# Zero tile per expert, marks behind the scores, weight maxima on odd steps, early first pairs, sums by VectorE alone

**Profile.** One profiled execution on the slowest core, in us unless ns is written; L12 is line 12 of the kernel. 1 busy time (PEld: TensorE's weight loads), 2 busy tenths in 40 slices (PEclk: granted clock), 3 DMA queues, 4 the chain that ended last, 5 costly groups with the idle time before them and its releaser, 6 DMA issues.

```text
span 945.2 us, 26594 instructions
## 1 busy us (share of the span) xinstructions
PE 606.5 (64%) x7097; PEld 492.4 (52%) x7097; DVE 749.0 (79%) x2245; ACT 569.6 (60%) x1468; POOL 588.0 (62%) x618
## 2 busy tenths in 40 slices
PE   3666665766566771103999999999999999600000
PEld 2555554555445661003887778788878788400000
DVE  7688888788888878631888888888888888569998
ACT  5876776877678773422777777777777777400000
POOL 3026777676766677860677777677777777733342
PEclk9855555555565555555999999999999999855555
DMA  9536565655555336994777777777777777399995
GB/s 268 147 93 202 196 189 174 201 186 180 185 175 174 108 120 201 309 285 120 214 226 226 228 223 226 209 227 221 227 229 225 215 226 223 121 356 355 345 340 207
DMA packets 137822, 202.76 MB, mean 215 GB/s; under 512 B 50576, under 2 KB 114064, under 8 KB 133584
## 3 DMA queue, kind: packets, MB, share of 16 engines
q1 hardware_dynamic: 106960, 119.24, 43.9%
q0 software_dynamic: 26112, 77.63, 22.1%
q10 hardware_dynamic: 4608, 4.20, 1.3%
HBM read 114.07 MB, written 86.93 MB: 213 GB/s over the span
## 4 chain that ended last, share of the span: by engine, by line
PE 37%; DVE 12%; issue 2%; DMA 1%; POOL 1%; ACT 1%; DVEq 0%; SPq 0%; ACTq 0%; POOLq 0%
PE gu_ps L1032 18%; PE y_ps L1053 9%; PE xT_ps L1021 6%; DVE yv L1174 4%; PE hT_ps L1043 3%; DVE xs L1181 3%; DVE yv L1177 2%; DVE ysum L1179 2%; DMA yl<-ytab 1%; POOL ytab L1191 0%; DVE yb L1154 0%; DVE hf L1139 0%; ACT hb L1091 0%; DVE xT L1121 0%; DMA ytab<-yb,ids 0%
## 5 line engine op out<-in xcount | busy, mean ns | idle before, releaser
L1191 POOL DMA_INDIRECT ytab<-yb,ids x288 | 278.8, 968 | 125.3 <-issue 79.4
L949 POOL DMA_INDIRECT xg<-xrow,slots x256 | 257.1, 1004 | 148.6 <-issue 71.9
L1032 PE MATMUL gu_ps<-wgu,xT 128*128 x1728 | 192.1, 248 | 7.2 <-DVE xT L1121 0.9
L1032 PEld LDWEIGHTS gu_ps<-wgu,xT 128*128 128x128 f16 x1728 | 128.9, 97 | 66.9 <-issue 44.6
L522 ACT ACTIVATE pr<-sc,nmax 128x64 f32<-128x64 f32 x512 | 125.3, 340 | 2.2 <-DVE nmax L646 2.1
L1021 PE MATMUL xT_ps<-identh,xt 128*128 128x128 f16 x1152 | 88.7, 220 | 57.9 <-DMA xt<-xg 57.9
L1053 PE MATMUL y_ps<-wdn,hT 96*128 x864 | 118.1, 272 | 0.1
L1091 ACT ACTIVATE hb<-hf,wfac 128x192 f16<-128x192 f32 x144 | 65.5, 455 | 67.7 <-DVE hf L1139 67.7
L1021 PEld LDWEIGHTS xT_ps<-identh,xt 128*128 128x128 f16 x1152 | 74.9, 99 | 58.7 <-DMA xt<-xg 58.7
L1078 ACT ACTIVATE xT<-xT_ps 128x512 f16<-128x512 f16 x144 | 85.9, 597 | 30.1 <-PE xT_ps L1021 27.0
L1154 DVE COPY yb<-y_ps 128x512 f32<-128x512 f32 x144 | 98.4, 684 | 0.8 <-PE y_ps L1053 0.8
(11 more groups left out here) (174 smaller groups left out, 1058.5 us busy)
## 6 DMA issues: line engine op xcount, KB each, us to landing
xt<-xg SPq DMA_DIRECT2D x288, 152.0 KB
yl<-ytab SPq DMA_DIRECT2D x32, 1024.0 KB, 7.3
cdup<-in_ctx_dram SPq DMA_DIRECT2D x64, 128.0 KB, 3.8
stage<-in_L_ffn_w_gate_dram SPq DMA_DIRECT2D x16, 384.0 KB, 3.8
stage<-in_L_ffn_w_up_dram SPq DMA_DIRECT2D x16, 384.0 KB, 3.7
stage<-in_L_ffn_w_down_dram SPq DMA_DIRECT2D x16, 384.0 KB, 5.0
xg<-zrow SPq DMA_DIRECT2D x33, 152.0 KB, 3.2
ytab<-yb,ids POOLq DMA_INDIRECT x288
```

The costliest lines, as they stand in the source:

```text
L949: nc.gpsimd.indirect_dma_start(xg, bass.IndirectOffsetOnAxis(ap=slots[b][:, j % 2, c:c + 1], axis=0), xrow[:, j % XR, :], None).then_inc(s ...
L1032: last = nc.tensor.matmul(gu_ps[b][:, t * GU:(t + 1) * GU], xT[b][:, t, src + half, :], wgu[:, part, half, bass.ds(at, GU)], start=(i == 0 ...
L1191: nc.gpsimd.indirect_dma_start(ytab_all, bass.IndirectOffsetOnAxis(ap=ids[q % RI][:, t:t + 1], axis=0), yb[r][:, t, :], None).then_inc(yb_ ...
```

**Timings so far.**

| | us |
|---|---|
| median of 3 runs | 948.98 (945.57 to 949.6) |
| profiled execution, its own time | 947.05 |
| its span | 945.2 |
| first indirect write to `xg` issued | 62.39 |
| last indirect write to `xg` issued | 421.42 |
| first load of a row tile on its queue | 435.2 |
| first / last indirect write to `ytab` issued | 451.69 / 825.50 |
| first load of the sums on its queue | 827.97 |
| VectorE / GpSimd / TensorE busy | 749.0 / 588.0 / 606.5 |

**Computes.**

```python
x = x + tanh(g_xattn) * mha(layernorm(x), ctx, ctx)
probs = softmax(layernorm(x) @ gate_w); w, sel = top_k(probs, 8); w /= w.sum(-1)
# each of the 4096 * 8 pairs (token, expert) that fits the capacity of its expert:
y = (silu(xg @ w_gate[e]) * (xg @ w_up[e])) @ w_down[e]
x = x + tanh(g_ffn) * sum over the 8 pairs of w * y
```

**Patch.** Six things. (1) Each expert's part of `xg` begins with a tile of zeros, written during the steps 4 to 19; a list's last, part-filled tile is read from up to 127 rows earlier, so that it ends at the last real row. Before, the 128 rows behind each expert's last row were zeroed, by 32 writes of 152 KB after the counts were known. (2) In the steps, TensorE turns the marks behind the values and the scores, and counts places at the step's end; ScalarE copies the marks behind the exponentials; the first group is gated, picked and weighed earlier. (3) The weight maxima go two to each odd step from 5 to 27, not one to every step; their reduction by GpSimd comes after tile 25, not 21; 4 pieces are split within the steps (8 before) and 20 after them. (4) Two small operations fewer in each group's norm and counts. (5) TensorE takes the hidden rows and results of the first two pairs at once, and not one pair later; Silu is called once at the end of the first block. (6) The first add of the sums covers all eight rows on VectorE; GpSimd adds nothing.

```diff
-    ETILES = T // P + 1
+    ETILES = T // P + 2
...
-                    sp.wait_ge(list_step, 1)
-                    for e in range(E):
-                        row = nc.sync.value_load(pad_list[0:1, e:e + 1], min_val=0, max_val=E * EROWS - P)
-                        sp.dma_start(zeros_to(bass.ds(row, P)), zrow[:, :]).then_inc(pads_out, 16)
+                        if k >= 4 and zeroed < E:
+                            for e in range(zeroed, min(E, zeroed + 2)):
+                                sp.dma_start(xg[e * EROWS:e * EROWS + P, :].rearrange("(a b) r -> a (b r)", a=ZROWS), zrow[:, :]
+                                             ).then_inc(zeros_out, 16)
...
 # TensorE, step k
+                        if late == 0:
+                            places(0)
                         if has(k - 1):
                             turn_exp(k - 1, 0)
                             turn_exp(k - 1, 1)
-                        if late is not None:
-                            turn_marks(late)
+                        if g == 0:
+                            turn_x(0)
                         if has(k - 1):
                             values(k - 1)
-                        if late is not None:
-                            places(late)
+                        if g == 0:
+                            gate(0)
                         if has(k + 1):
                             scores(k + 1)
+                        if g == 0:
+                            turn_marks(0)
+                        if late:
+                            turn_marks(late)
...
                         if has(k + 2):
                             turn_qk(k + 2)
...
+                        if late:
+                            places(late)
...
 # ScalarE, step k: exps(k), features(g), marks(late), spread_values, queries, keys, gate_exps(late)
...
-            MAX_AT, SCALES_AT = 1, 30
-            SPLIT_OF = {31: range(0, 1), 32: range(1, 3), 33: range(3, 5), 34: range(5, 8)}
-            SPLIT_LAST = range(8, 3 * NWP)
+            MAX_OF = {5 + 2 * i: range(2 * i, 2 * i + 2) for i in range(3 * NWP // 2)}
+            MAX_LAST, SHARED_AFTER, SCALES_AT = 27, 25, NT + 1
+            SPLIT_OF = {NT + 1: range(0, 2), NT + 2: range(2, 4)}
+            SPLIT_LAST = range(4, 3 * NWP)
...
 # TensorE, pair q
-                        if q + 1 < PAIRS:
+                        if q + 1 < PAIRS and q not in (1, 2):
                             turn_rows(q + 1)
                         if 0 <= q - 1 < PAIRS:
                             turn_hidden(q - 1)
-                        if 0 <= q - 2 < PAIRS:
+                        if q in (1, 2):
+                            turn_rows(q + 1)
+                        if 1 <= q <= 2:
+                            down(q - 1, e[q - 1])
+                        elif 2 <= q - 2 < PAIRS:
                             down(q - 2, e[q - 2])
...
 # VectorE, sums of tile t
-                        nc.vector.tensor_tensor(yv[:, :, :], yl[b][:, 4:6, :], yl[b][:, 6:8, :], ALU.add).then_inc(sum_step, 1)
+                        nc.vector.tensor_tensor(yv[:, :, :], yl[b][:, 0:4, :], yl[b][:, 4:8, :], ALU.add).then_inc(sum_step, 1)
                         dve.wait_ge(sum_step, 3 * t + 1)
-                        dve.wait_ge(half_done, t + 1)
-                        nc.vector.tensor_tensor(yv[:, :, :], yv[:, :, :], yg[t % 2][:, :, :], ALU.add).then_inc(sum_step, 1)
+                        nc.vector.tensor_tensor(yv[:, 0:2, :], yv[:, 0:2, :], yv[:, 2:4, :], ALU.add).then_inc(sum_step, 1)
...
-                        nc.gpsimd.tensor_tensor(yg[t % 2][:, :, :], yl[b][:, 0:2, :], yl[b][:, 2:4, :], ALU.add
-                                                ).then_inc(half_done, 1)
```

More of the change, by code:

```diff
@@ L182, in build @@
             la, lm, lb = (sc[0][0:E, :, :].rearrange("e h s -> e (h s)")[:, i * NL:(i + 1) * NL] for i in range(3))
-            lv, lr_left = (sc[1][0:E, :, :].rearrange("e h s -> e (h s)")[:, i * NL:(i + 1) * NL] for i in range(2))
-            nf = sbuf(phase, "nf", [E, 1], F32)
+            lv, lt, ll = (sc[1][0:E, :, :].rearrange("e h s -> e (h s)")[:, i * NL:(i + 1) * NL] for i in range(3))
+            nm = sbuf(phase, "nm", [E, 1], F32)
+            n1 = sbuf(phase, "n1", [E, 1], F32)
             le = sbuf(phase, "le", [1, NL], F32)
@@ L277, in weight_pieces @@
             def weight_pieces(k):
-                return range(k - MAX_AT, k - MAX_AT + 1) if MAX_AT <= k < MAX_AT + 3 * NWP else ()
+                return MAX_OF.get(k, ())
             def split_pieces(k):
@@ L311, in _ @@
                                      ).then_inc(small_in, 16)
+                    natural(2)
                     doubled(1)
-                    natural(2)
+                    natural(3)
                     doubled(2)
-                    for i in range(2, len(LOADS)):
-                        load_x(i)
+                    load_x(2)
+                    natural(4)
+                    doubled(3)
                     for n in range(RINGW):
@@ L319, in _ @@
                     loaded = RINGW
-                    def zeros_to(row):
-                        return xg[row, :].rearrange("(a b) r -> a (b r)", a=ZROWS)
                     sp.wait_ge(pad_set, 1)
-                    sp.dma_start(zeros_to(slice(E * EROWS, E * EROWS + P)), zrow[:, :]).then_inc(spare_out, 16)
+                    zeroed = 0
                     for k in range(STEPS):
-                        natural(k + 3)
-                        doubled(k + 3)
-                        taken = len(range(0, max(0, min(k - MAX_AT, 3 * NWP)))) + sum(len(SPLIT_OF.get(i, ())) for i in range(k))
+                        natural(k + 5)
+                        if k:
+                            doubled(k + 3)
+                        for i in range(3, len(LOADS)):
+                            if k == 2 * i - 5:
+                                load_x(i)
+                        taken = sum(len(MAX_OF.get(i, ())) + len(SPLIT_OF.get(i, ())) for i in range(k))
                         while loaded < min(6 * NWP, taken + RINGW):
@@ L432, in places @@
                                 nc.tensor.matmul(pos_ps[:, t, :], onesb[:, :], mk[:, 0, :], start=False, stop=False)
-                            last = nc.tensor.matmul(pos_ps[:, t, :], onesb[:, :], cum_run[:, :], start=False, stop=True)
+                            for h in range(2):
+                                last = nc.tensor.matmul(pos_ps[:, t, :], onesb[:, :], cum_run[:, h, :], start=False, stop=(h == 1))
                         last.then_inc(place_done, 1)
@@ L459, in _ @@
                             turn_qk(k + 2)
-                        if g is not None:
+                        if g:
                             gate(g)
+                        if late:
+                            places(late)
                     pe.wait_ge(weigh_step, WEIGH * NG)
-                    nc.tensor.matmul(n_ps, cum_run[:, :], onesb[:, 0:1], start=True, stop=True)
-                    nc.tensor.matmul(nrow_ps, onesb[:, 0:1], cum_run[:, :], start=True, stop=True).then_inc(n_done, 1)
+                    for t in range(2):
+                        last = nc.tensor.matmul(n_ps, cum_run[:, t, :], onesb[:, 0:1], start=(t == 0), stop=(t == 1))
+                    last.then_inc(n_done, 1)
                     pe.wait_ge(list_step, 6)
                     nc.tensor.matmul(s0_ps, tri[0:E, 0:E], cb[:, :], start=True, stop=True).then_inc(s0_done, 1)
-                    pe.wait_ge(list_step, 12)
-                    nc.tensor.matmul(rows_ps, onesf[:, 0:1], lb, start=True, stop=True)
+                    pe.wait_ge(list_step, 14)
+                    nc.tensor.matmul(rows_ps, scale128[:, :], lb, start=True, stop=False)
+                    nc.tensor.matmul(rows_ps, onesf[:, 0:1], lt, start=False, stop=True)
                     nc.tensor.matmul(exps_ps, onesf[:, 0:1], lv, start=True, stop=True)
-                    pe.wait_ge(list_step, 13)
-                    nc.tensor.matmul(left_ps, onesf[:, :], lr_left, start=True, stop=True).then_inc(sums_done, 1)
+                    nc.tensor.matmul(left_ps, onesf[:, :], ll, start=True, stop=True).then_inc(sums_done, 1)
                 @block.scalar
@@ L575, in _ @@
                         g, late = GROUP_OF.get(k), GROUP_OF.get(k - 1)
+                        if late == 0:
+                            marks(0)
                         if has(k - 1):
@@ L578, in _ @@
                             turned_exp(k - 1, 1)
-                        if late is not None:
-                            marks(late)
+                        if g == 0:
+                            features(0)
                         if has(k):
                             exps(k)
-                        if late is not None:
-                            gate_exps(late)
-                        if g is not None:
+                        if g:
                             features(g)
+                        if late:
+                            marks(late)
```

(81 more changed lines are left out.)

83 lines of the change are left out of this document (40 added, 43 removed).

**Predicted.** The first block was taken to end with GpSimd's 256 indirect writes, the second near TensorE's and GpSimd's limits, the sums with DMA. 949 - 26 (first block) - 1 (second) - 9 (sums) = 913 us, range 897 to 931.

**Outcome.** The kernel now needs 2.3% less time.

The changed kernel took 925.91 us (median; 924.01 to 927.08), the kernel before 948.51 beside it: a ratio of 0.9765, 95% interval 0.9736 to 0.9793. The profiled span fell from 945.2 to 924.8 us. The row "row tiles load" has the start of the first load itself (435.94); the 435.2 in the profile before is the step that reads its row number.

| | before | after | gained |
|---|---|---|---|
| first write to `xg` begins | 62.39 | 65.21 | -2.8 |
| last write to `xg` ends | 422.38 | 410.93 | 11.5 |
| row tiles load (on the queue) | 435.94 | 420.07 | 15.9 |
| from there to the first load of the sums | 392.03 | 400.51 | -8.5 |
| from there to the end of the span | 117.2 | 104.2 | 13.0 |

What follows compares the result with a forecast made beforehand.

Steps and rivals of the forecast that it cites:

- the main cause: First block: marks turned behind the scores end VectorE's 2.35 us wait per group, giving back 16 of 21 us.
- The sums: Sums at the kernel's end: VectorE alone about 3.0 us a tile, DMA then limits at 3.05 to 3.3; 9 us less.
- The first group weighed earlier: Start of the first block: weighing the first group earlier starts GpSimd about 6 us sooner.
- The zero writes leaving the busy end of the first block: First block's tail: the 32 zero writes leave it, taking off about 6 of its 9 us excess.
- The first expert pairs: Second block: taking the first pairs early starts GpSimd's writes sooner but holds TensorE; 1 us gained.
- Twenty late pieces of weight and not 16: First block, behind the last step: 20 pieces of weight follow instead of 16, priced at 2 us lost.
- The way to a slower end that the forecast named: First block: copied marks cost VectorE 3 us in each of 16 groups, late weights 10, sums save 9; about 990, unlikely.

**Why the prediction held within its range, and where its steps missed.**

A time of 913 us was forecast and 925.9 measured: the direction and the main cause were right, but of a forecast gain of 36 us only 22.6 came (20.4 between the two profiled spans), and steps of both signs were wrong. The start of GpSimd's writes, its writes behind the reduction of the weight maxima and the first expert pairs came out 23 us worse than forecast together; the sums, and an end of the zero writes that was not in the forecast, came out 8 us better. That the time lay within the stated range of 897 to 931 owes something to this luck.

**The main cause, as forecast: the first block ends with GpSimd's indirect writes to `xg`, and TensorE's order had starved them.** Before, TensorE turned the marks (which experts each token chose) ahead of a tile's values, so that VectorE waited for the values and gave GpSimd its slots late. The forecast was that moving the marks behind the values and scores would take away VectorE's wait of 2.35 us in each group and give GpSimd 16 us. GpSimd's writes follow each other every 1.264 us when nothing holds them; what they took beyond that, ahead of the reduction of the weight maxima, fell from 19.8 us (176 writes) to 4.4 (208 writes): 15.4. With that one order put back the kernel took 941.4 us, some 17 more, and this excess was 24.2 us.

**The sums: the mechanism was right, the limit mis-sized.** The forecast took 9 us, because at the 355 to 387 GB/s seen with the DMA engines full a tile could not go below 3.05 to 3.3 us. The stretch became 13.0 us shorter: VectorE alone takes 3.03 us from tile to tile, and the loads and stores kept up at 400 GB/s. The full busy share of the DMA engines had been no ceiling. The 3.51 us that the forecast took for a tile before is the stretch to the end of the span divided by 32; from tile to tile it was 3.40. With GpSimd's adds put back the stretch of the sums grew by 13.5 us, and the kernel took 934.7.

**The first group weighed earlier: forecast 6 us sooner, measured 2.8 us later.** VectorE, in order, waited 7.3 us for ScalarE's exponential of the gates, which had stayed behind the exponentials of the scores. With it put ahead the first write came at 57.45 us, not 65.21, and the kernel took 919.7. The start itself is also slower: tile 0's values reach VectorE at 30.4 us and not 26.0. Of these 4.4 us 2.9 come from GpSimd, which makes its constants 8.2 us later in the kernel in which it adds nothing; with its adds in the sums put back, and no edit near the start, the values came at 27.5 and the first write at 62.26. Why GpSimd starts late stays open. The other 1.5 us fit VectorE's new order, which puts tile 0's scores ahead of the norms of tiles 2 to 7 (ready at 17.5 us in that run, 13.8 before); this is read from the trace and was not tried by itself.

**The zero writes leaving the busy end of the first block: forecast 6 us off GpSimd's writes, measured none.** The excess of the writes behind the reduction was 10.6 us before, for 80 writes, and 11.5 after, for 48. DMA engines near full were not what held GpSimd up; VectorE's splits of the weights were: without its last 20 low parts the excess was 1.0 us, with the DMA engines at a share of 1.09. With the zero writes moved back behind the steps the kernel took 924.4 us, no worse. What the change did gain here was not in the forecast: in the old kernel those writes reached 10.5 us beyond GpSimd's last, and held the block for about 4.4 us, read from its trace.

The Trainium skill, page "SBUF — State Buffer", section "Who interferes with whom", says that a VectorE instruction with two SBUF inputs contends with a GpSimd instruction that reads SBUF. The split has two such inputs, and the trace agrees, if GpSimd's write, which takes its slots from SBUF, is counted as such an instruction: one write lasted 5.39 us under ten splits in a row, 0.96 us being the usual time. The sums agree too: the last operation of a tile, with two SBUF inputs, took 0.48 us by itself and 1.51 beside GpSimd's add.

**The first expert pairs: forecast 1 us gained, measured 8.5 lost.** That taking them early would hold TensorE stood in the forecast, but was priced at next to nothing. TensorE waited 1.81 and 2.36 us for the hidden rows of two pairs, in which it could have turned and multiplied the next ones; its granted clock, 0.82 from 430 to 440 us and 0.84 from 440 to 450, was at full speed only from 450 on. GpSimd, which needs 2.53 us of the 2.6 for each pair, then had no slack to catch up in. With the old lag put back the block took 392.1 us and not 400.5, and the kernel 915.5.

**Twenty late pieces of weight and not 16: forecast 2 us lost, not measured by themselves.** VectorE's last split ends at 397.5 us, ahead of GpSimd's last write at 410.9, so the pieces don't end the block. They cost through GpSimd: the low parts of these 20 made 10.5 of the 11.5 us of excess, and that excess is 0.9 us more than before the change.

**The way to a slower end that the forecast named did not come.** VectorE shows no wait for places from 65 to 340 us in the kernel after. Its terms add up to 998 us, not the 990 stated.

**What to carry to other kernels.**

Find the engine whose own stream sets the end of a stage, and count its time as operations times pace; what is left is what a better order can give, and an earlier start of that stream counts like a faster pace (7.8 us earlier at its start were 6.4 at its end here). When an operation is moved forward in one engine's program, look at every engine that feeds it, since one that stays behind takes the gain back (7.3 us here), and don't put a chain of dependent work ahead of independent work at a stage's start (8.5 us here). A full DMA share beside a slow GpSimd write proves nothing: see first what VectorE does in that time. And after an edit at one end of a kernel look at its other end too: without GpSimd's adds in the sums the first write came 3.0 us later.

**What the runs showed of the hardware that was not expected.**

- The share of busy DMA engines hardly tells their rate. In the sums, from 836 to 930 us before and from 828 to 915 after:

```profile
836.00:930.00 94.00, 0.00 (x0) 0.00 (x0) 88.35 (x110) 0.00 (x0) 37.46 (x29) 0.50 0.98 353
```

```profile
828.00:915.00 87.00, 0.00 (x0) 0.00 (x0) 80.68 (x115) 0.00 (x0) 0.00 (x0) 0.50 1.01 400
```

  The same loads and stores ran at 353 and at 400 GB/s, with shares of 0.98 and 1.01.
- A VectorE operation on six elements of each partition lasted 17.69 us beside two fills of SBUF that GpSimd made at the start of the run without the last low parts (10.33 and 6.91 us), and ended with the second. Work on an engine that idles was not free.
- GpSimd stood idle for 7.2 to 8.6 us between its first fills and its identity matrix in the six kernels in which it adds nothing in the sums, and for 0.31 us in the two in which it does. The edit with which it comes and goes lies at the kernel's other end; the cause is open.
